# The first chunk's x in halves ahead of the loop, and the order of the first scores, in a fused attention and feed-forward kernel

**Profiler page.** The page is one execution under the profiler, slowest core; times in us unless marked ns, Lnnn a source line. Parts: engine busy times, 40 slices in busy tenths (PEclk is TensorE's granted clock), DMA queues, the critical chain, the costliest instruction groups (busy, mean ns, idle before and its releaser), DMA issues.

```text
span 293.5 us, 4894 instructions
## 1 busy us (share of the span) xinstructions
PE 279.1 (95%) x1531; PEld 235.1 (80%) x1531; DVE 238.7 (81%) x716; ACT 177.5 (60%) x291; POOL 110.7 (38%) x119
## 2 busy tenths in 40 slices
PE   7899789999999999999999999999999999999990
PEld 3598678888888888888888888888888888778990
DVE  3977898869997798869898798878898678768845
ACT  2688255583477645592576645593565734686980
POOL 4434363325413473324613463325713434203601
PEclk9999999999999999999999999999999999999997
DMA  6569200101101020010201020010200020000101
GB/s 169 194 257 355 76 0 3 36 1 41 32 0 36 0 71 0 4 32 15 56 0 36 0 71 0 0 36 0 71 0 0 0 71 1 2 0 0 39 0 40
DMA packets 14908, 12.83 MB, mean 44 GB/s; under 512 B 912, under 2 KB 13200, under 8 KB 14896
## 3 DMA queue, kind: packets, MB, share of 16 engines
q1 hardware_dynamic: 13648, 9.46, 10.3%
q0 software_dynamic: 864, 2.88, 2.9%
q10 hardware_dynamic: 384, 0.33, 0.6%
HBM read 10.57 MB, written 2.10 MB: 43 GB/s over the span
## 4 chain that ended last, share of the span: by engine, by line
PE 76%; ACT 11%; DVE 7%; issue 2%; DMA 2%; POOL 0%; SPq 0%; DVEq 0%; POOLq 0%
PE bank L411 23%; PE bank L412 23%; PE bank L384 9%; PE bank L394 5%; PE bank L366 3%; ACT L604 3%; PE bank L357 3%; PE bank L370 2%; ACT gelu_t L660 2%; DMA att<-in_att_w 2%; ACT qk_t L604 1%; ACT h_hi L662 1%; PE bank L474 1%; ACT z_t L668 1%; PE bank L402 1%
## 5 line engine op out<-in xcount | busy, mean ns | idle before, releaser
L660 ACT ACTIVATE gelu_t<-bank,vec 128x512 f32<-128x512 f32 (+1 forms) x72 | 47.2, 655 | 49.6 <-PE bank L412 49.0
L411 PE MATMUL bank<-h_hi,ffn_hi 128*128 128x512 f32 (+1 forms) x180 | 66.0, 375 | 0.0
L412 PE MATMUL bank<-h_lo,ffn_hi 128*128 128x512 f32 (+1 forms) x180 | 64.6, 367 | 0.0
L411 PE MATMUL bank<-g_hi,ffn_hi 128*128 128x512 f32 (+1 forms) x144 | 51.5, 367 | 0.0
L412 PE MATMUL bank<-g_lo,ffn_hi 128*128 128x512 f32 (+1 forms) x144 | 51.3, 366 | 0.0
L1083 POOL TENSOR_TENSOR rstd_x<-arg_x,minus_half 128x4 f32<-128x4 f32 (+1 forms) x17 | 22.1, 1303 | 49.3 <-DVE arg_x L756 43.0
L652 ACT ACTIVATE silu_h<-bank,vec 128x512 f32<-128x512 f32 (+1 forms) x36 | 23.0, 642 | 29.2 <-PE bank L412 29.1
L411 PEld LDWEIGHTS bank<-h_hi,ffn_hi 128*128 128x128 f32 x180 | 34.0, 189 | 6.2 <-issue 1.5
L412 PEld LDWEIGHTS bank<-h_lo,ffn_hi 128*128 128x128 f32 x180 | 34.0, 189 | 4.7
L1113 POOL TENSOR_SCALAR h_hi<-silu_h 128x512 fp32r<-128x512 f32 (+1 forms) x36 | 26.4, 735 | 24.3 <-DVE silu_h L892 24.3
L912 DVE TENSOR_TENSOR h_lo<-gelu_t,h_hi 128x512 fp32r<-128x512 f32 (+1 forms) x36 | 25.9, 733 | 11.7 <-ACT h_hi L662 11.6
(11 more groups left out here) (123 smaller groups left out, 546.9 us busy)
## 6 DMA issues: line engine op xcount, KB each, us to landing
ffn<-in_ffn_w SPq DMA_DIRECT2D x5, 512.0 KB, 5.6
ffn_hi<-in_ffn_w POOLq DMA_DIRECT2D x5, 512.0 KB, 5.4
x_res<-in_x SPq DMA_DIRECT2D x8, 256.0 KB, 2.9
x_in<-in_x SPq DMA_DIRECT2D x7, 256.0 KB, 2.6
out_x<-y_out SPq DMA_DIRECT2D x7, 256.0 KB, 2.4
att<-in_att_w SPq DMA_DIRECT2D x1, 320.0 KB, 5.5
ffn<-in_ffn_w SPq DMA_DIRECT2D x1, 256.0 KB, 7.2
ffn_hi<-in_ffn_w POOLq DMA_DIRECT2D x1, 256.0 KB, 8.2
```

What stands on the lines that cost most here:

```text
L411: pe.matmul(ps, ffn_hi[:, w], hi, start=start, stop=False)
L412: return pe.matmul(ps, ffn_hi[:, w], lo, start=False, stop=stop)
L660: act.activation(gelu_t[:, m, s], bank[b0 + m][:, s], ACT.Gelu, scale=col(scale + m))
```

**Old kernel.**

| what | before |
|---|---|
| median of 3 runs | 295.61 us |
| the profiled execution's own time | 295.26 us |
| its span in the trace | 293.5 us |
| granted TensorE clock, mean of the span | 0.993 |
| TensorE busy | 279.1 us (95%) |
| VectorE busy | 238.7 us (81%) |
| ScalarE busy | 177.5 us (60%) |
| GpSimd busy | 110.7 us (38%) |
| TensorE's share of the chain that ended last | 76% |
| first product of the loop's feed-forward part begins | 37.06 us |

**Reference program.**

```python
normed = layernorm(x) * ln_g + ln_b                 # x already normalized once
hid = silu(normed @ W_h + b_h); v, gate = hid[..., :HID], hid[..., HID:]
qk = silu(normed @ W_qk + b_qk)
quad_q, lin_q, quad_k, lin_k = [qk * os_gamma[h] + os_beta[h] for h in range(4)]
attn = relu(quad_q @ quad_k.T / G + rel_pos_bias) ** 2      # inside groups of 32
out = attn @ v + lin_q @ (lin_k.T @ v / n)                  # n = 256, a whole row
att = (gate * out) @ W_out + b_out + normed_x
x = x + layernorm(att)
h = silu(lin(x_n, w1)) * lin(x_n, w2)                       # x_n = layernorm(x)
h = gelu(lin(h, h1)); h = gelu(lin(h, h2))
x = x + layernorm(lin(h, w3))
```

**Modification.** The first x is loaded by two transfers, one issued by SyncE and one by ScalarE, each with two tiles. Its normalization, turning, rounding and low part are done in two halves of 256 columns; the second half is turned into another bank. One filler product of TensorE fewer stands before the first projection. The first linear scores are cut in two: first those of the other tile, then the first two tiles' values, then those of the same tile, then the last two tiles' values. VectorE's statistics of the second x move behind the scaling of the values' weights, in two pieces; their aggregation moves behind the first biased scores. The four copies of the relative bias go from VectorE to GpSimd.

```diff
--- before.py
+++ after.py
@@ -42,7 +42,7 @@
 BUCKETS = 32
 MAX_DIST = 128
 EPS = 1e-5
-WARM_UP, WAIT_SPLIT, WAIT_WEIGHTS = 7, 2, 4
+WARM_UP, WAIT_SPLIT, WAIT_WEIGHTS = 7, 1, 4
 MASKED = -1e38
 
 
@@ -175,13 +175,15 @@
         B_SAME, B_OTHER = 6, 3
 
         B_REL, B_BIAS, B_SPARE = (3, 0), 2, 1
-        B_SAME0 = 0
+        B_SAME0, B_TURN_REST = 0, 5
+        half, rest = slice(0, ROW), slice(ROW, CHUNK)
 
         B_LAST_Z, B_Z = 3, 1
 
 
         vec_in, att_in, x_loaded, res_loaded = sem("vec_in"), sem("att_in"), sem("x_loaded"), sem("res_loaded")
-        x1_loaded = sem("x1_loaded")
+        x1_loaded, x_rest_in = sem("x1_loaded"), sem("x_rest_in")
+        x_half_set, xt_half_ps, xt_half_hi = sem("x_half_set"), sem("xt_half_ps"), sem("xt_half_hi")
         rel_in, ident_in, bout_in, bias_in = sem("rel_in"), sem("ident_in"), sem("bout_in"), sem("bias_in")
         ffn_in = [sem(f"ffn_in{p}") for p in range(len(FFN_PIECES))]
         out_w_in = sem("out_w_in")
@@ -281,7 +283,7 @@
                 sp.dma_start(out_chunks[f], y_out[:, :, :]).then_inc(out_free, 16)
 
             sp.sem_inc(out_free, 16)
-            load_residual(0)
+            sp.dma_start(x_res[:, 0:TILES // 2, :], x_chunks[0][:, 0:TILES // 2, :]).then_inc(res_loaded, 16)
             sp.dma_start(vec[:, :], vectors).then_inc(vec_in, 16)
             sp.dma_start(att[:, 0:WOUT], att_w[:, 0:WOUT]).then_inc(att_in, 16)
             sp.dma_start(ident[:, :], identity).then_inc(ident_in, 16)
@@ -358,18 +360,23 @@
                                      head_t[:, QUAD_Q, cols(t)], start=True, stop=True)
                 last.then_inc(sim_ps, 1)
 
-            def linear_scores(i):
-
-
+            def other_scores(i):
                 pe.wait_ge(lin_heads, i + 1)
                 for t in range(TILES):
                     last = pe.matmul(bank[B_OTHER][:, cols(t)], head_t[:, LIN_K, cols(t)],
                                      head_t[:, LIN_Q, cols(t ^ 1)], start=True, stop=True)
                 last.then_inc(other_ps, 1)
+
+            def same_scores(i):
+                pe.wait_ge(lin_heads, i + 1)
                 for t in range(TILES):
                     last = pe.matmul(bank[same_bank(i)][:, cols(t)], head_t[:, LIN_K, cols(t)],
                                      head_t[:, LIN_Q, cols(t)], start=True, stop=True)
                 last.then_inc(same_ps, 1)
+
+            def linear_scores(i):
+                other_scores(i)
+                same_scores(i)
 
             def mix(i, blocks=range(KH)):
 
@@ -495,7 +502,14 @@
                                  b_less_g[:, 0:1], start=True, stop=True)
             last.then_inc(bias_ps, 1)
             pe.wait_ge(ident_in, 16)
-            turn_x_hat(0)
+            pe.wait_ge(x_half_set, 1)
+            for t in range(TILES // 2):
+                last = pe.transpose(bank[B_TURN][:, cols(t)], x_hat[:, t, :], ident[:, :])
+            last.then_inc(xt_half_ps, 1)
+            pe.wait_ge(x_hat_set, 1)
+            for t in range(TILES // 2, TILES):
+                last = pe.transpose(bank[B_TURN_REST][:, cols(t)], x_hat[:, t, :], ident[:, :])
+            last.then_inc(xt_ps, 1)
             pe.matmul(bank[B_BIAS][:, 0:HID], b_less_g[:, :], att[:, WV:WV + HID],
                       start=True, stop=True).then_inc(bias_ps, 1)
             keep_busy(WAIT_SPLIT)
@@ -503,9 +517,11 @@
             project_gate(0)
             similarities(0)
             pe.wait_ge(rel_row_set, 2)
-            linear_scores(0)
+            other_scores(0)
             pe.wait_ge(att_split, 2)
-            project_v(0)
+            project_v(0, range(TILES // 2))
+            same_scores(0)
+            project_v(0, range(TILES // 2, TILES))
             mix(0, [0])
             turn_x_hat(1)
             mix(0, [1])
@@ -667,6 +683,7 @@
                 act.wait_ge(w3_ps, f + 1)
                 act.mul(z_t[:, s], bank[b0 + B_LAST][:, s], col(C_S3)).then_inc(z_set, 1)
 
+            act.dma_start(x_res[:, TILES // 2:TILES, :], x_chunks[0][:, TILES // 2:TILES, :]).then_inc(x_rest_in, 16)
             act.dma_start(hot[0:BUCKETS, :], one_hot).then_inc(rel_in, 16)
             act.dma_start(rel[0:BUCKETS, :], rel_emb).then_inc(rel_in, 16)
             act.wait_ge(consts_set, 1)
@@ -684,7 +701,11 @@
             act.wait_ge(att_scaled, 1)
             act.copy(att_hi[:, WG:WOUT], att_g[:, WG:WOUT]).then_inc(att_rounded, 1)
             scale_rel_row(1)
-            round_x_hat(0)
+            act.wait_ge(xt_half_ps, 1)
+            act.activation(xt_hi[:, half], bank[B_TURN][:, half], ACT.Identity, bias=ones[:, :]).then_inc(xt_half_hi, 1)
+            act.wait_ge(xt_ps, 1)
+            act.activation(xt_hi[:, rest], bank[B_TURN_REST][:, rest], ACT.Identity, bias=ones[:, :]
+                           ).then_inc(xt_hi_set, 1)
             act.wait_ge(gqk_set, 1)
             activations_qk(0)
             act.wait_ge(att_scaled, 2)
@@ -925,22 +946,36 @@
             dve.memset(minus_half[:, :], -0.5)
             dve.memset(ones[:, :], 1.0)
             dve.memset(rel_bias[:, :], MASKED).then_inc(consts_set, 1)
-            x_statistics(0)
-
+            dve.wait_ge(res_loaded, 16)
+            for t in range(TILES // 2):
+                dve.bn_stats(bn["x0"][:, t, :], x_res[:, t, :])
+            dve.wait_ge(x_rest_in, 16)
+            for t in range(TILES // 2, TILES):
+                last = dve.bn_stats(bn["x0"][:, t, :], x_res[:, t, :])
+            last.then_inc(bn_done["x0"], 1)
+            dve.wait_ge(bn_done["x0"], 1)
+            for t in range(TILES):
+                last = dve.bn_aggr(mv["x0"][:, t, :], bn["x0"][:, t, :])
+            last.then_inc(mv_done["x0"], 1)
+            arguments("x0", 0, once=False, twice=True)
+            arguments("x0", 1)
             dve.wait_ge(vec_in, 16)
             dve.tensor_tensor(b_less_g[:, :], col(C_LNB).broadcast_to([P, P]), col(C_LNG).broadcast_to([P, P]),
                               ALU.subtract).then_inc(b_less_g_set, 1)
             dve.wait_ge(att_in, 16)
             dve.tensor_scalar(att_g, att[:, 0:WOUT], col(C_LNG), None, ALU.mult).then_inc(att_scaled, 1)
-            x_normalize_twice(0)
+            dve.wait_ge(rstd_done["x0"], 1)
+            normalize("x0", x_hat, of(x_res), x_half_set, root=TILES, tiles=range(TILES // 2))
+            normalize("x0", x_hat, of(x_res), x_hat_set, root=TILES, tiles=range(TILES // 2, TILES))
             dve.wait_ge(att_rounded, 1)
             dve.tensor_tensor(att_lo[:, WG:WOUT], att_g[:, WG:WOUT], att_hi[:, WG:WOUT].bitcast(F32),
                               ALU.subtract).then_inc(att_split, 1)
-            dve.wait_ge(x1_loaded, 16)
-            for t in range(TILES):
-                last = dve.bn_stats(bn["x"][:, t, :], x_in1[:, t, :])
-            last.then_inc(bn_done["x"], 1)
-            low_x_hat(0)
+            dve.wait_ge(xt_half_hi, 1)
+            dve.scalar_tensor_tensor(xt_lo[:, half], bank[B_TURN][:, half], 1.0, xt_hi[:, half].bitcast(F32),
+                                     ALU.add, ALU.subtract)
+            dve.wait_ge(xt_hi_set, 1)
+            dve.scalar_tensor_tensor(xt_lo[:, rest], bank[B_TURN_REST][:, rest], 1.0, xt_hi[:, rest].bitcast(F32),
+                                     ALU.add, ALU.subtract).then_inc(xt_lo_set, 1)
             dve.wait_ge(bias_ps, 2)
             dve.tensor_tensor(bias_gqk[:, :], bank[B_BIAS][:, HID:HID + KH + 1], col(C_BG, KH + 1),
                               ALU.add).then_inc(gqk_set, 1)
@@ -951,23 +986,23 @@
             dve.wait_ge(att_scaled, 1)
             dve.scalar_tensor_tensor(att_g[:, WV:WG], bias_sum[:, :], 1.0 / DIM, att_g[:, WV:WG],
                                      ALU.mult, ALU.add).then_inc(att_scaled, 1)
+            dve.wait_ge(x1_loaded, 16)
+            for t in range(TILES // 2):
+                dve.bn_stats(bn["x"][:, t, :], x_in1[:, t, :])
+            quadratic_heads(0)
+            dve.wait_ge(att_rounded, 2)
+            dve.tensor_tensor(att_lo[:, WV:WG], att_g[:, WV:WG], att_hi[:, WV:WG].bitcast(F32),
+                              ALU.subtract).then_inc(att_split, 1)
+            for t in range(TILES // 2, TILES):
+                last = dve.bn_stats(bn["x"][:, t, :], x_in1[:, t, :])
+            last.then_inc(bn_done["x"], 1)
+            dve.wait_ge(rel_bias_set, P // GROUP)
+            bias_similarities(0)
             dve.wait_ge(bn_done["x"], 1)
             for t in range(TILES):
                 last = dve.bn_aggr(mv["x"][:, t, :], bn["x"][:, t, :])
             last.then_inc(mv_done["x"], 1)
             arguments("x", 0, twice=True)
-            quadratic_heads(0)
-            dve.wait_ge(att_rounded, 2)
-            dve.tensor_tensor(att_lo[:, WV:WG], att_g[:, WV:WG], att_hi[:, WV:WG].bitcast(F32),
-                              ALU.subtract).then_inc(att_split, 1)
-
-            dve.wait_ge(rel_block_in, 16)
-            for g in range(P // GROUP):
-                s = slice(g * GROUP, (g + 1) * GROUP)
```

(11 more changed lines are left out.)

**Predicted.** The prediction took a chain of handovers from first x to first mix as the bound: 0.85 us from halves, with reordering a mix gain of 1.05, partly kept behind the second x; 295.6 - 1.0 = 294.6 us, range 294.0 to 295.4.

**Outcome.** About level: a run takes 0.33% less time than it did.

| what | before | after |
|---|---|---|
| median | 295.55 us (14 runs, 294.98 to 296.24) | 294.40 us (14 runs, 293.61 to 296.31) |
| ratio of the times | 1 | 0.9967, 95% interval 0.9951 to 0.9983 |
| the profiled execution's own time | 295.26 us | 293.86 us |
| its span | 293.5 us | 292.0 us |
| first product of the loop | 37.06 us | 35.73 us |

What follows compares the result with a forecast made beforehand.

Steps and rivals of the forecast that it cites:

- The path: From first x to first mix no engine is full; handovers set the time, and TensorE's list carries the shift into the loop.
- The halves: First x: rounding 256 columns (about 0.40 us, whole 0.69) while the rest is turned ends the low part about 0.85 us earlier.
- The clearing of VectorE's list: Second x's statistics end later in VectorE's list, putting its root at 15.5 us; x_hat begins near 17.45 instead of 17.31.
- The order of scores and values: First values between the two linear scores, worth 0.20 us; the mix begins near 17.05 us instead of 18.09.
- The second x: Its normalization ends at 17.4 us and its turning comes at 19.0; the gating behind keeps only part of its gain; cost 0.05.
- The load in halves: First x's load buys nothing by itself: normalization stands behind the weights' scaling in VectorE's list and still starts at 7.89 us.
- The way to the other side: Second half of x delays bias inputs, products and copies; GpSimd's root waits, second x_hat over 1 us late; 296.3 us, slower 0.09.
- The sum: Whole kernel: the shift reaches the loop through TensorE's list, 295.6 - 1.0 = 294.6 us.

**Why the prediction was right, and which of its terms were off.**

The main cause of the gain is that the first x is turned by TensorE, rounded by ScalarE and given its low part by VectorE in halves, so that these steps overlap. The changed kernel without the load in halves and the new order of scores took 294.73 us, 0.9978 of the time before (0.9958 to 0.9997), about 0.65 us; the changed kernel with only the halves of these steps undone took 0.9994 (0.9980 to 1.0008). In the traces the way from the first normalization to the first qk activation (ScalarE's work on the first products of queries and keys) shrank from 3.98 to 3.37 us, and stood at 3.98 to 3.99 in every kernel that turned x in one piece, also where one filler product was gone, VectorE's list was cleared and the bias copies were on GpSimd.

- **The path.** The prediction said that a chain of handovers bounds this stretch and that TensorE's list carries any shift into the loop unchanged. It held: the first mix came 1.35 us earlier, the output projection 1.35, the loop 1.33.
- **The halves, predicted at 0.85 us.** The overlap came as predicted, but smaller: 0.61 us in the changed kernel's trace, 0.75 with the load undone. Pieces of 256 columns took 0.47 us to round, not the 0.40 assumed from a copy of that width, and the first turning came later than x allowed. It waited for the identity's transfer until 8.15 us in the changed kernel, and stood behind TensorE's bias products until 9.02 with the load undone.
- **The clearing of VectorE's list.** The prediction counted the moved statistics only as a delay for the second x. They are also a part of the gain, of a size that stays open. Without the load and the new order of scores the kernel took 294.73 us, and with the statistics of the second x also put back 295.19. In the two traces the loop began 28.57 and 28.88 us behind the first normalization, but only 0.10 of these 0.31 us is the low part waiting for the statistics; some 0.20 is a later turning, since TensorE's bias-table products happened to take 3.27 us instead of 2.36.
- **The order of scores and values, predicted at 0.20 us.** This step failed: it is worth 0.04 to 0.06 us. TensorE works through scores and values without a gap in both orders. What the order saves is only the short wait for the activation of values ahead of the mix: from the first qk activation to the mix it was 6.22 us before and 6.16 after.
- **The second x, predicted to cost 0.05 us.** It cost nothing in the trace: its normalized tiles were there at 18.12 us, and TensorE turned them at 18.54.
- **The load in halves, predicted to buy nothing.** Alone it bought nothing that can be measured, 0.9998 (0.9986 to 1.0009). The reason given, that the normalization stands behind the scaling of the weights, holds where the weights land late; but the place predicted for it, 7.89 us, did not. In eight traces the scaling began between 6.36 and 7.81 us, at 6.36, 6.75, 7.13 and 7.81 with x in halves, and at 6.87, 7.18, 7.37 and 7.81 with x in one transfer. So 0.68 of the 1.33 us between the two traces is a place that scatters this much in either form, and isn't shown to be the change's. Where the weights land early, a second bound shows, which the prediction left out: the normalization also needs GpSimd's root of x. With x in one transfer the first root ended between 7.31 and 7.46 us, and in one of these traces the normalization waited for it until 7.50, though the scaling had begun at 6.87; with x in halves it ended between 6.39 and 6.58, and in two of those traces the normalization began at 6.83 and 7.21. An estimate from these rows: of the 0.68 us, 0.1 to 0.3 are the load's; no times show it.
- **The way to the other side.** The prediction named one way to a slower kernel: the second half of x delays the bias table's transfer, and with it GpSimd's root and the second x. A longer execution with a late table was seen once, but by another path. In the changed kernel with the old order of scores TensorE stood still for 0.76 us and then ran at about half rate until about 14.4 us; that execution took 297.67 us. The second x was not its cause. The wait goes with the load in halves: TensorE waited for the table by 0.23, 0.50 and 0.76 us in three of the four traces with that load, and in none of the four without. That the wait brought the slow stretch isn't shown: behind the waits of 0.23 and 0.50 us the table's products took 1.88 and 1.94 us, the shortest of all, and without a wait 2.11 to 3.27. One execution of the kernel before, with x in one transfer, took 298.22 us as well.

The sum, 1.0 us, agrees with the measured 0.98, partly by luck: the terms of the change that the traces confirm make 0.65 us (0.61 and 0.04), and the rest of 0.98 stays open. The interval of the measured gain, 0.5 to 1.45 us, holds 0.65 too. The changed kernel measured 0.9967 (0.9951 to 0.9983), with its load undone 0.9979 (0.9969 to 0.9988); the intervals overlap, so whether the load adds about 0.3 us on top of the halves isn't settled.

**What to carry to other kernels.**

Where three engines hand one block to each other, cutting it in two pays about the part of a piece's time that then overlaps (here 0.61 us), and the list of the engine at the end of the chain should hold nothing long at that moment; a piece of half the width takes more than half the time (0.47 of 0.69 us here). Reordering work of an engine that has no gap there gains only the wait at its end. And when two traces differ at a place that a transfer's landing sets, count from a fixed event behind it, here the first normalization, before giving the difference to the change.

**What the runs showed of the hardware.**

- The landing of the same 320 KB of weights, asked for 1.84 to 1.85 us after the span's start, let VectorE begin anywhere from 6.36 to 7.81 us in eight executions.
- 256 KB of x in one transfer of SyncE landed 3.8 us after its issue and let the statistics begin at 4.63 to 4.68 us; as two halves from two engines they landed after 2.6 to 3.1 us and let the statistics begin at 3.70 to 3.89, about 0.9 us earlier. The Trainium skill, "DMA: Bandwidth & Descriptors", section "Issuing engines are not separate DMA queues", says that transfers started by several engines run on the same DMA engines and interleave, and that starting them from more than one saves only the time to start them. An issue of x took 0.45 to 0.49 us here, about half of the 0.9 us; no run issued both halves from one engine, so whether the rest came from the second engine or from the cut into two transfers isn't shown.
- TensorE's rate at the start varied from one execution to the next, and what it did just before doesn't order it. Behind the same seven warm-up products, the four products of the bias table took 2.11, 2.36, 2.44, 3.20 and 3.27 us without a wait, 1.88 and 1.94 us behind waits of 0.23 and 0.50 us, and 3.57 us behind one of 0.76 us. In that last execution products of 128x512 began 0.43 us apart until about 14.4 us and 0.23 us apart later, the lower and the upper of the two levels, 1.2 and 2.4 GHz. The view by windows reads a granted clock of 1.00 over both stretches, so only the rows show it. The Trainium skill, "TensorE: Matmul & The Clock Gate", says in "What's actually happening" that the engine starts throttled and that activity releases it, with which these rows agree, and in "Seeing it yourself" that the trace's clock events can be unreliable, with which the reading of 1.00 agrees.
